# The last product of a 1-core layer stack: who scales, rounds, adds the bias and takes the maximum

**Profile.** How to read it: one execution, slowest core, us unless ns; L and a number is a source line. 1 busy time by engine, 2 the same in 40 slices (tenths; PEclk the granted TensorE clock), 3 DMA queues, 4 the chain that set the end, 5 groups by cost and what they waited for, 6 DMA issues and landing times. The chain is left out here.

```text
span 1208.4 us, 18723 instructions
## 1 busy us (share of the span) xinstructions
PE 919.9 (76%) x5575; PEld 607.7 (50%) x5576; DVE 578.3 (48%) x1230; ACT 412.9 (34%) x804; POOL 403.8 (33%) x739
## 2 busy tenths in 40 slices
PE   7688758776249999945678749997999977787732
PEld 5465537642127777723455415564666664555511
DVE  4788835644322222227998532221111136768827
ACT  4345533322003233314666422221222216555610
POOL 5556635431560000036775211100000025555512
PEclk9799978968559999975988769998999968788955
DMA  5780000000121111127410030002111110000002
GB/s 166 263 295 2 1 22 26 0 9 0 66 91 52 63 63 61 61 68 261 175 32 10 1 107 30 22 18 66 44 46 50 40 28 15 14 15 6 1 1 69
DMA packets 60182, 71.25 MB, mean 59 GB/s; under 512 B 8171, under 2 KB 51923, under 8 KB 60115
## 3 DMA queue, kind: packets, MB, share of 16 engines
q1 hardware_dynamic: 55507, 57.81, 14.4%
q0 software_dynamic: 4608, 12.59, 3.2%
HBM read 45.73 MB, written 24.64 MB: 58 GB/s over the span
## 5 line engine op out<-in xcount | busy, mean ns | idle before, releaser
L1549 PE MATMUL PS<-WE,tmp 128*128 x496 | 185.8, 518 | 0.0
L1193 DVE TENSOR_TENSOR tmp<-PS,tmp 128x352 f32<-128x352 f32 (+1 forms) x78 | 47.4, 608 | 260.2 <-ACT tmp L851 260.2
L540 POOL TENSOR_TENSOR tmp<-tmp,small 128x616 f32<-128x616 f32 x96 | 116.5, 1214 | 107.3 <-DVE small L969 104.0
L505 POOL DMA_INDIRECT WE<-ys,slot_u x32 | 32.5, 1016 | 341.2 <-DMA ys<-tmp 335.3
L1549 PEld LDWEIGHTS PS<-WE,tmp 128*128 128x128 f32 x496 | 91.5, 194 | 60.4 <-issue 36.2
L764 ACT ACTIVATE tmp<-PS 128x768 f32<-128x768 f32 x96 | 77.8, 810 | 112.2 <-PE PS L1373 111.5
L851 ACT ACTIVATE tmp<-PS 128x352 f32<-128x352 f32 (+1 forms) x78 | 41.4, 530 | 218.7 <-PE PS L1549 218.7
L1569 PE MATMUL PS<-WE,tmp 128*128 (+1 forms) x418 | 101.0, 380 | 2.1 <-DVE tmp L1205 2.1
L1284 PE MATMUL PS<-ident,XN 128*128 128x128 f32 x240 | 49.5, 342 | 67.7 <-ACT XN L700 53.7
L1371 PE MATMUL PS<-ident,tmp 128*128 128x128 f32 x384 | 69.6, 311 | 40.1 <-POOL rsx L527 21.8
L635 POOL DMA_INDIRECT xs<-tmp,slot_u x48 | 46.5, 969 | 121.2 <-DVE tmp L1180 111.5
(11 more groups left out here) (204 smaller groups left out, 1623.6 us busy)
## 6 DMA issues: line engine op xcount, KB each, us to landing
tmp<-xs SPq DMA_DIRECT2D x62, 128.0 KB, 2.0
ys<-tmp SPq DMA_DIRECT2D x62, 128.0 KB, 1.7
xs<-WE SPq DMA_DIRECT2D x4, 1536.0 KB, 9.5
WE<-in_L_w SPq DMA_DIRECT2D x16, 352.0 KB, 7.1
WE<-in_L_rgT SPq DMA_DIRECT2D x8, 512.0 KB, 9.9
WE<-in_L_ruT SPq DMA_DIRECT2D x8, 512.0 KB, 10.0
WE<-in_L_rdT SPq DMA_DIRECT2D x8, 512.0 KB, 10.2
X<-in_x SPq DMA_DIRECT2D x8, 256.0 KB, 6.7
```

Of the source, the lines that this page charges most:

```text
L540: pool.tensor_tensor(sc, sc, spread(mx[:, q], SK), ALU.add).then_inc(shifted, 1)
L1193: dve.tensor_tensor(HH[:, q, 0:F], PS[:, 2 * q + 1, 0:F], SL[:, q, 0:F], ALU.mult).then_inc(hh_ready, 1)
L1549: last = pe.matmul(PS[:, 2 * q + k, 0:F], XS[:, q, c], w, start=c == 0, stop=c == G - 1)
```

**Old kernel.**

| | us |
|---|---|
| median of 3 runs | 1204.61 (1202.12 to 1209.27) |
| the profiled execution, its own time | 1210.15 |
| its span in the trace | 1208.4 |
| last attention's final evacuation (ScalarE) starts | 1163.95 |
| last VectorE add ends | 1205.70 |

**Computes.**

```python
x = x + L3_xattn(layernorm(x), ctx_1024, ctx_1024, L3_xattn_Wq, ...)
x = x + L3_ffn(layernorm(x), L3_ffn_weight_int8, L3_ffn_weight_scale, L3_ffn_bias)

def L3_ffn(x, weight_int8, weight_scale, bias):
    x2 = x.reshape(-1, K)
    x_scale = jnp.maximum(jnp.abs(x2).max() / 127.0, EPS)
    x_int8 = jnp.clip(jnp.round(x2 / x_scale), -128, 127).astype(jnp.int8)
    acc_i32 = dot(x_int8, weight_int8.T)
    out = acc_i32.astype(jnp.float32) * x_scale * weight_scale.T
    return (out + bias).reshape(B, S, -1)
```

**Patch.** The maximum over the partitions is taken by TensorE and VectorE: a transpose puts the 128 values into one row of PSUM, VectorE reduces the row, and a product with a row of ones puts the result on every partition. GpSimd's all-reduce is gone. GpSimd adds the bias to X in the attention's slots, batch by batch, once the batch has been normalised. ScalarE scales and rounds, in two passes per batch, with no clipping; VectorE only scales the product and adds it. QB, QI, R1 and the product's PSUM bank exist twice, and the loops of this stage over the batches are unrolled on the three engines that compute in it.

```diff
@@ -98,6 +98,7 @@
         epsv = sb("epsv", [P, T])
         amax = sb("amax", [P, B])
         qsc = sb("qsc", [P, 4])
+        rounding = sb("rounding", [P, 2])
         rank8 = sb("rank8", [P, E])
         LG = sb("LG", [P, NT, E])
         PR = sb("PR", [P, NT, E])
@@ -180,11 +181,13 @@
         slot_f = slotff.rearrange("p (k t) -> p k t", k=2)
 
         W8f, WBf = WE[:, 0:G * D], WE[:, G * D:2 * G * D]
-        QAf, QBf, QIf, R1f = carve((G * S, G * S, G * S, G * S))
+        QBf, QIf, R1f = carve((2 * G * S, G * S, 2 * T * D))
         W8 = W8f.bitcast(I8)[:, 0:G * D]
         WBF = WBf.bitcast(BF16)[:, 0:G * D].rearrange("p (g n) -> p g n", g=G)
-        QI = QIf.bitcast(BF16)[:, 0:G * S].rearrange("p (g s) -> p g s", g=G)
-        QA, QB, R1 = map(halves, (QAf, QBf, R1f))
+        QB = QBf.rearrange("p (u g s) -> p u g s", u=2, g=G)
+        QI = QIf.bitcast(BF16).rearrange("p (u g s) -> p u g s", u=2, g=G)
+        R1 = R1f.rearrange("p (u t d) -> p u t d", u=2, t=T)
+        onesrow = WE[0:1, 3 * EW:3 * EW + P]
         PS = ctx.enter_context(nc.psum_tensor("PS", [P, 8, 512], F32))
         BANK_PT, BANK_OT, BANK_X = 4, 6, 7
         FIRST_BANK, LEFT_BANK = 1, 3
@@ -222,7 +225,7 @@
         tri_ready = sem("tri_ready")
         taken_ready = sem("taken_ready"); count_psum = sem("count_psum")
         qi_ready = sem("qi_ready"); f_psum = sem("f_psum"); f_taken = sem("f_taken")
-        part_amax = sem("part_amax"); biased = sem("biased"); all_amax = sem("all_amax"); w8_ready = sem("w8_ready")
+        part_amax = sem("part_amax"); biased = sem("biased"); amax_row = sem("amax_row"); row_amax = sem("row_amax"); all_amax = sem("all_amax"); scale_ready = sem("scale_ready"); q_rounded = sem("q_rounded"); w8_ready = sem("w8_ready")
         out_bias = sem("out_bias"); shift_ready = sem("shift_ready")
         held = sem("held"); x_final = sem("x_final"); stored = sem("stored")
         block = ctx.enter_context(nc.Block())
@@ -538,11 +541,17 @@
                         pool.wait_ge(max_ready, u + 1)
                         sc = SC[:, s % 4].rearrange("p (h k) -> p h k", k=SK)
                         pool.tensor_tensor(sc, sc, spread(mx[:, q], SK), ALU.add).then_inc(shifted, 1)
+                    bt = batch_at(transpose_slot, s)
+                    if bt is not None and stage == "a3":
+                        pool.wait_ge(xn_ready, norms + order["out", bt] + 1)
+                        pool.tensor_tensor(x_of(bt), x_of(bt), repeat(rows[:, 1], T), ALU.add).then_inc(biased, 1)
                     if stage in FED_FROM:
                         gathers(stage, s)
 
 
             pool.memset(epsv[:, :], EPS)
+            pool.memset(rounding[:, 0:1], ROUND)
+            pool.memset(rounding[:, 1:2], -ROUND)
             pool.memset(halfpow[:, :], -0.5)
             pool.memset(ident[:, :], 0.0)
             pool.memset(headmask[:, :], DH ** -0.5)
@@ -663,12 +672,10 @@
             end_stage(pool, "s2")
             end_stage(pool, "e2")
             all_rows_out(None)
+            pool.memset(onesrow, 1.0)
+            pool.wait_ge(last_loaded, 16 * 3)
             attention("a3")
             end_stage(pool, "a3")
-            pool.wait_ge(part_amax, 1)
-            pool.partition_all_reduce(qsc[:, 1:2], qsc[:, 0:1], P, bass.bass_isa.ReduceOp.max).then_inc(all_amax, 1)
-            with pool.Fori(0, B) as b:
-                pool.tensor_tensor(x_of(b), x_of(b), repeat(rows[:, 1], T), ALU.add).then_inc(biased, 1)
             end_stage(pool, "q3")
 
 
@@ -871,6 +878,25 @@
             experts("e2")
             keys_evacuate(G, False)
             attention("a3")
+
+            def rounded(b):
+
+                after(act, qi_ready, b - 1)
+                act.activation(QB[:, b % 2], XT[:, b, :, 1:S + 1], ACT.Identity, scale=qsc[:, 3:4],
+                               bias=rounding[:, 0:1]).then_inc(q_rounded, 1)
+
+            def whole_numbers(b):
+
+                act.wait_ge(q_rounded, b + 1)
+                after(act, f_psum, b - 1)
+                act.activation(QI[:, b % 2], QB[:, b % 2], ACT.Identity, bias=rounding[:, 1:2]).then_inc(qi_ready, 1)
+
+            act.wait_ge(scale_ready, 1)
+            for b in range(B + 1):
+                if b < B:
+                    rounded(b)
+                if b > 0:
+                    whole_numbers(b - 1)
             end_stage(act, "q3")
 
 
@@ -1244,33 +1270,24 @@
             attention("a3")
 
             dve.tensor_reduce(qsc[:, 0:1], amax[:, :], AX.X, ALU.max).then_inc(part_amax, 1)
+            dve.wait_ge(amax_row, 1)
+            dve.tensor_reduce(qsc[0:1, 1:2], PS[0:1, 2, 0:P], AX.X, ALU.max).then_inc(row_amax, 1)
             dve.wait_ge(all_amax, 1)
-            dve.tensor_scalar(qsc[:, 2:3], qsc[:, 1:2], 1.0 / 127.0, EPS, ALU.mult, ALU.max)
+            dve.tensor_scalar(qsc[:, 2:3], PS[:, 3, 0:1], 1.0 / 127.0, EPS, ALU.mult, ALU.max)
             dve.drain()
-            dve.reciprocal(qsc[:, 3:4], qsc[:, 2:3])
-            dve.drain()
-
-            def quant_body(pair, j, live):
-
-                n = pair * 2 + j
-                if live(0):
-                    dve.tensor_scalar(QA, xt_of(n), qsc[:, 3:4], 127.0, ALU.mult, ALU.min)
-                if live(1):
-                    dve.wait_ge(f_psum, n)
-                    dve.scalar_tensor_tensor(out=R1, in0=PS[:, 0].rearrange("p (t d) -> p t d", t=T),
+            dve.reciprocal(qsc[:, 3:4], qsc[:, 2:3]).then_inc(scale_ready, 1)
+            for b in range(B + 1):
+                if b < B:
+                    dve.wait_ge(f_psum, b + 1)
+                    dve.scalar_tensor_tensor(out=R1[:, b % 2], in0=PS[:, b % 2].rearrange("p (t d) -> p t d", t=T),
                                              scalar=qsc[:, 2:3], in1=repeat(rows[:, 0], T),
                                              op0=ALU.mult, op1=ALU.mult).then_inc(f_taken, 1)
-                dve.drain()
-                if live(0):
-                    dve.tensor_scalar(QB, QA, -128.0, ROUND, ALU.max, ALU.add)
-                if live(1):
-                    dve.wait_ge(biased, n)
-                    dve.tensor_tensor(x_of(n - 1), x_of(n - 1), R1, ALU.add).then_inc(x_final, 1)
-                dve.drain()
-                if live(0):
-                    dve.tensor_scalar(QI, QB, -ROUND, None, ALU.add).then_inc(qi_ready, 1)
-
-            software_pipeline(dve, quant_body, 2, 1, 1, B // 2)
+                if b > 0:
+                    dve.wait_ge(biased, b)
+                    dve.wait_ge(f_taken, b)
+                    dve.tensor_tensor(x_of(b - 1), x_of(b - 1), R1[:, (b - 1) % 2], ALU.add).then_inc(x_final, 1)
+                if 0 < b < B:
+                    dve.drain()
             end_stage(dve, "q3")
 
 
@@ -1597,10 +1614,14 @@
             pe.wait_ge(kt_ready, 2 * G)
             attention("a3")
             pe.wait_ge(w8_ready, 1)
-            with pe.Fori(0, B) as b:
+            pe.wait_ge(part_amax, 1)
+            pe.transpose(PS[0:1, 2, 0:P], qsc[:, 0:1], ident[:, :]).then_inc(amax_row, 1)
+            pe.wait_ge(row_amax, 1)
+            pe.matmul(PS[:, 3, 0:1], onesrow, qsc[0:1, 1:2], start=True, stop=True).then_inc(all_amax, 1)
+            for b in range(B):
                 pe.wait_ge(qi_ready, b + 1)
-                pe.wait_ge(f_taken, b)
-                two_tiles(0, QI, WBF).then_inc(f_psum, 1)
+                after(pe, f_taken, b - 1)
+                two_tiles(b % 2, QI[:, b % 2], WBF).then_inc(f_psum, 1)
             end_stage(pe, "q3")
```

**Predicted.** The prediction took one chain behind the last attention to set the end, with VectorE pacing the changed stage: 1204.6 - 22.9 for the stage + 3 given back in the attention = 1185 us, range 1177 to 1193.

**Outcome.** New time over old: 0.9843, so faster.

| | before | changed |
|---|---|---|
| median of 4 runs, us | 1203.4 (1202.12 to 1209.27) | 1189.82 (1185.1 to 1192.4) |
| ratio to before | | 0.9843, 95% interval 0.9812 to 0.9873 |
| the profiled execution: own time / span, us | 1210.15 / 1208.4 | 1189.59 / 1187.9 |
| VectorE's first step on the scores of the last attention starts, us | 999.78 | 998.63 |
| from there to VectorE's maximum over amax | 164.84 | 168.58 |

The kernel is faster by 1.6% by the ratio; the two medians, of four runs each, differ by 13.6 us, 1.1%. The two spans differ by 20.5 us: the last stage is 23.3 us shorter, the attention ahead of it 3.7 us longer, and the rest is the start of the attention, 1.2 us earlier in this execution, and the tail. In the last stage TensorE's granted clock was 0.50 of full speed in both kernels, the lower of its two levels (1.2 GHz), so the clock has no part in the 23.3 us.

A forecast was written before the change was run, and what follows sets the result against it.

The forecast's parts named there:

- the last stage: Behind the last attention, from VectorE's maximum to its last add: 18.2 us in place of 41.1, 23 us fewer.
- the 6.48 us of issue behind it: Between GpSimd's all-reduce and its first bias add: this wait holds the chain and goes with the all-reduce.
- the scale be ready in 2.0 us: Transpose, one-row maximum, one-column product and two small scale operations replace the all-reduce, estimated at 2.0 us.
- The rival named for a slower result: TensorE, ScalarE, VectorE each pay 6.48 us entering new code (+19.5), adds hold attention (+10): about 1211 us; slower 0.02.
- The pace of the batches: Last stage: VectorE sets the pace at about 1.65 us a batch; ScalarE's two passes need 1.3.
- Filling the pipeline: Start of the last stage's batches: three ScalarE passes and one product of 1.03, about 3.0 us.
- the eight batches: Last stage after filling: eight batches at VectorE's pace cost 13.2 us.
- The 0.60: Cost in us taken for one 128x512 ScalarE pass in the last stage; two passes 1.3 a batch with gaps.
- The gaps of 0.1 us between VectorE's steps: Last stage: allowance in VectorE's about 1.65 us a batch, beside scaled product 0.75 and add 0.69.
- What the attention gave back: GpSimd's 1.26 us adds delay its row-sum copies by up to 0.9 us in six batches; about 3 us in all.

**Why the prediction came close, and where it did not.**

The forecast was 1185 us with a range of 1177 to 1193; the median was 1189.8, inside it. The main cause of the gain is the last stage: from VectorE's maximum to its last add it fell from 41.1 to 17.8 us, where 18.2 was forecast.

**Where the 23.3 us came from.** The parts are taken in this order, and in another they could share out differently. With only the maximum moved to TensorE the stage took 35.5 us: 5.6 less. With the bias adds out of the stage too, but VectorE quantising in its old loop, it took 31.0 us: 4.5 less. Giving that loop second buffers, the unrolled order and two passes in place of three brought it to 22.0: 9.0 less. Putting these passes on ScalarE brought it to 17.8: 4.2 less. So ScalarE's part is the smallest, and the largest is a serial loop turned into a pipeline with one pass fewer. The 4.5 belong to the old loop: in the changed kernel the adds put back into the stage cost it only 0.4.

**The all-reduce.** The prediction said that GpSimd's all-reduce and the 6.48 us of issue behind it (time in which GpSimd waited for nothing that the profile shows) would both vanish, and the scale be ready in 2.0 us. It took 2.06, against 4.8 before. The all-reduce had needed other code on GpSimd: it began 5.6 us behind a pool configuration, and the first bias add 6.9 us behind a second one. The rival named for a slower result, that the 6.48 us were the price of entering any new loop, fell: with the maximum alone moved to TensorE, the same loop of adds began 0.25 us behind VectorE's maximum. The Trainium skill (GPSIMD Engine Reference, section Instruction dispatch) says that the first call into newly loaded GpSimd code pays about 6 us that no instruction in the profile shows; the two waits of 5.6 and 6.9 us agree in size.

**The pace of the batches.** This step failed, though the sum held. The prediction gave ScalarE 0.60 us a pass and let VectorE set the pace at 1.65 us a batch. ScalarE's passes took 0.81 and 0.71, and both engines ran at 1.46 a batch: ScalarE sets the pace until its last pass, and VectorE's 0.75 and 0.68 are as long. Filling the pipeline took 3.4 us (scale ready to the first scaled product) in place of 3.0, the eight batches 12.4 in place of 13.2, and the errors cancelled. The 0.60 came from an evacuation that reads PSUM and only copies; the normalising pass, which reads SBUF with a scale and a bias per row, took 0.59 us for half as many columns in the profile before, and was the nearer row (88 instructions; duration in ns, shortest/median/longest; first and last start):

```profile
L700 ACT ACTIVATE XN<-X,SHIFTS,RSTDS x88: 584/590/608, 14.4 to 1162.1; 128x256 f32<-128x256 f32 x88
```

The gaps of 0.1 us between VectorE's steps were taken over from a loop that drained at each step. The changed loop drains once a batch, with a gap of 0.11 us there, and its scaled product and add overlap by 0.08.

**What the attention gave back.** The prediction took about 3 us for GpSimd's adds in the slots, by way of TensorE's wait for GpSimd's copy of the row sums. The attention grew by 3.7 us, and that wait from 18.2 to 22.5. With the adds put back behind the attention, the rest of the change kept, the wait was 18.2 again, the attention 4.0 us shorter than in the changed kernel, and the stage only 0.4 us longer. Over all traces the attention took 162.6 to 164.8 us without adds in its slots and 166.9 to 170.0 with them. TensorE's mean granted clock in it differs between traces; in the four at 0.82 of full speed it took 164.6 and 164.8 us without adds and 168.8 and 170.0 with them, while the changed kernel's 168.6 stands at 0.84, so the 3.7 is probably too low. Some 0.9 us of the 3.7 was not foreseen: the last batch's add ends at 1165.78 and GpSimd releases the closing barrier only at 1167.2, while ScalarE, the last engine there before, is done at 1166.3. With the adds behind the attention, VectorE's maximum starts 0.06 us behind ScalarE's end. What was not asked is whether the adds had to leave the stage at all: once the all-reduce was gone they kept ahead of VectorE, and with them behind the attention the kernel took 0.9797 of the time before (0.9765 to 0.9828) against 0.9843 (0.9812 to 0.9873) with them in the slots. The intervals overlap a little; in the two traces attention and stage together took 182.8 us with them behind and 186.4 with them in the slots.

**The total.** 23.3 less 3.7 is 19.6 us, and with the terms outside 20.5 between the two profiled executions, as forecast to a microsecond (19.9). That agreement is partly luck: the profiled execution of the kernel before, 1210.2 us, was slower than all four runs behind its median. The medians differ by 13.6 us, a third less than forecast; by the ratio, 0.9843, it is 18.9. Runs of either kernel lie 7 us apart, and across the traces the last attention began anywhere from 992.4 to 1000.5 us where the start was undisturbed, with nothing but a few small memsets edited ahead of it, so the total does not resolve more. The longer executions of one kernel had mostly the lower mean granted clock: 1185.1 us at 0.870 and 1192.4 at 0.863 in the changed kernel, 1195.0 at 0.867 and 1207.3 at 0.850 with only the maximum moved. What makes the clock and that beginning vary was not tried.

**What to carry to other kernels.**

Look for GpSimd instructions that need other code than their neighbours: their price stands as issue both ahead of them and ahead of the next ordinary instruction, and removing one can pay more than its own duration. Before moving work to another engine, ask how much of the loop's period is waiting between links: second buffers, an interleaved order and one pass fewer, which no run separates, were together worth 9.0 us, and the other engine 4.2. And when a slow neighbour goes, ask again whether the work that it had delayed still has to move; here the move cost more than it saved.

**What the runs showed of the hardware that was not expected.**

- GpSimd's loaded code outlives the execution. With the bias adds moved into the attention and the all-reduce left as GpSimd's last work, the next execution's first index instruction began at 13.8 us in place of 1.9, and the kernel took 1.0078 of the time before; one two-column multiplication behind the all-reduce, itself begun 6.7 us behind its configuration, brought the instruction to 2.2 us and the ratio to 0.9986. In the kernel before, whose bias adds stand behind the all-reduce, it began at 1.9.
- An add on GpSimd stretched VectorE's steps between SBUF tiles, from 0.43 to 1.31 us and from 0.68 to 1.75 in the kernel before (two of its adds to 0.90 and 0.92 in the changed kernel with the bias adds behind the attention), and left its scaled product out of PSUM alone (0.74 and 0.75). The Trainium skill (SBUF — State Buffer, section Who interferes with whom) says that only VectorE's two-port modes and its instructions with two SBUF inputs contend with GpSimd. The rows agree for the add, which has two SBUF inputs, and for the scaled product, which has one; that the 0.43 us step ran in such a mode is not named in them.
- A ScalarE pass over 128x512 cost 0.81 us from SBUF with a scale and a bias per partition, 0.71 from SBUF to BF16 with a bias, and 0.60 as a plain copy out of PSUM. Which of source, scale and bias makes the difference was not separated.
